# First transfers cut and reordered on two queues, and rows of ones written on the chip, in a two-layer attention and mixture-of-experts kernel

## The chip, the cores and the metric

The kernel runs on the 8 cores of one Trainium2 chip. Each core takes two of the 16 sequences and runs the same program on its own data; nothing is exchanged between cores. The time is the device time of the slowest core, in microseconds.

## The reference

Two decoder layers act on x (16 sequences of 128 tokens, width 128). Each layer is self-attention, cross-attention on a context of 128 tokens, then a mixture of 8 experts with two chosen per token; 16 heads of width 8. Cut to what matters:

```
def layer0(x, ctx):
    x = layernorm(x + mha(x, x))            # with biases on q, k, v, o
    x = layernorm(x + mha(x, ctx))
    return layernorm(x + moe(x))            # relu experts, top 2 of 8, softmax gates
def layer1(x, ctx, m_self, m_cross):
    x = x + mha(rmsnorm(x), mask=m_self)    # no biases, masked
    x = x + mha(rmsnorm(x), ctx, mask=m_cross)
    return x + shared(rmsnorm(x)) + moe(rmsnorm(x))   # silu experts plus one shared expert
out = layer1(layer0(x, ctx), ctx, mask0, mask1)
```

## The kernel before, in words

A core's two sequences are called batches 0 and 1. Attention runs in four stages (self and cross of each layer); the experts of a layer follow its cross-attention. All engines follow one handwritten order, the string ORDER: it lists pieces such as `kproj.0.0` (batch 0, stage 0), and each engine takes its own kinds of pieces from it, in this order, and waits on semaphores where a piece needs another engine's result. An engine that waits holds everything behind it in its own list.

Stage 0 of a batch begins with `kproj` on TensorE (L351 keys, L354 values) and `qproj` (L365 queries), from the input XF and the first weights WA0. ScalarE then evicts the keys with a mask and a bias (piece kh, tile KHM, L598) and the queries (qh, qf, L611). VectorE makes the remainder AB of the keys (ab, L711), copies values (va, L737), spreads queries (qa, L742) and half of the keys over the heads (ka, L727, tile A); POOL spreads the other half (kc, L1010) and makes KB (kb, L1031) and the queries' low part. The score matmuls of a first pass (s1, L390) give row maxima (L748), which come back transposed as a shift (nt, L414; sc on ScalarE, L622; sd on VectorE, L772) and enter the second pass (s2, L442 and L444), whose result goes through exp (L631) to the value matmul.

The upper half of KB (64 partitions) holds constant rows: in partition p the block c is all ones where p mod 32 is c, otherwise zero. They multiply the shift in the second pass. The kernel before brings them from memory by two transfers issued on POOL (L1063); the first second-pass matmul of each batch waits for both.

The constants stand in one tile CV: 24 columns of biases, norm weights and masks (`N_COLS`), then the identity matrix, the gate weights and the expert biases, 200 columns of 4 bytes in all. At its start ScalarE makes scaled biases CB from the bias columns (L583, L585) and a bf16 copy IDB of the identity (L588); IDB is read from stage 2 on only. KHM needs CB and a mask column. The fp32 identity is first read by the transpose L414.

SP issues all other transfers without waiting: first weights WA0 (384 KB), x_feat (XF, 128 KB), constants (CV, 100 KB), context, weights of stage 1, rows (RV), x_tok (Xin), then the experts' weights in the order of use. VectorE and POOL wait for CV before their first piece. POOL's piece x0 (residual_input, L1039 to L1044) needs RV and Xin and stands in its list between the keys of batch 0 and those of batch 1. TensorE runs WARM_UP matmuls on zeros (L537) before its first piece.

Of the kernel before, what the change touches and what calls it, by code (L numbers as in the profile page):

```python
# [39 lines left out]
NB = B // CORES  # L40
# [19 lines left out]
LO, CM, QM = N_COL, N_COL + 1, N_COL + 1 + CS  # L60
N_COLS = QM + JS

# [29 lines left out]
ka.0.0 qf.1.0 ql.0.0 kh.1.0 s1.0.0.0 s1.0.0.1 mx.0.0.0 s1.0.0.2 mx.0.0.1 s1.0.0.3 kb.0.0 nm.0.0.0  # L92
mx.0.0.2 nt.0.0.0 sc.0.0.0 sd.0.0.0 x0.0 mx.0.0.3 s2.0.0.0 nm.0.0.1 ab.1.0 s2.0.0.1 ex.0.0.0
ka.1.0 kc.1.0 va.1.0 nt.0.0.1 av.0.0.0 sd.0.0.1 sc.0.0.1 kb.1.0 ex.0.0.1 qa.1.0 s2.0.0.2 s2.0.0.3
# [50 lines left out]
"""  # L145
WARM_UP = 8

# [6 lines left out]

def two_layers(nc, x_tok, x_feat, ctx_feat, masks, att_w, w1_0, w2_0, w1_1, w2_1, rows, consts, b2, ones,
               out):
    ctx = ExitStack()
    with ctx:
# [7 lines left out]
        def sem(name):  # L166
            return ctx.enter_context(nc.semaphore(name))
# [79 lines left out]
        def banks(name):  # L247
# [62 lines left out]
        @block.sync  # L310
        def _(sp):
            sp.dma_start(WA[0][:], att_w[0]).then_inc(att_in[0], 16)
            sp.dma_start(XF[:], x_feat).then_inc(x_in, 16)
            sp.dma_start(CV[:], consts).then_inc(const_in, 16)
            sp.dma_start(CF[:], ctx_feat).then_inc(c_in, 16)
            sp.dma_start(WA[1][:], att_w[1]).then_inc(att_in[1], 16)
            sp.dma_start(RV[:], bass.AP(rows.tensor, 0, [[0, 128], [1, N_ROWS]]))\
                .then_inc(rows_in, 16)
            sp.dma_start(Xin[:], x_tok).then_inc(t_in, 16)
            sp.dma_start(B2[:], b2).then_inc(b2_in, 16)  # L320
            for e in range(NE):
# [12 lines left out]
            for b in range(NB):  # L334
                sp.wait_ge(out_done[b], 16)

        @block.tensor
        def _(pe):
            def kproj(b, st):

                pe.wait_ge(att_in[st], 16)
                if st == 0:
                    pe.wait_ge(x_in, 16)
                elif st % 2:
                    pe.wait_ge(c_in, 16)

                    pe.wait_ge(ot1[b], st)
                else:
                    pe.wait_ge(xt[b], 3)
                for a in range(2):  # L350
                    i = pe.matmul(SC[0][b][:, a * S:(a + 1) * S], WA[st][:, KW + a * D:KW + (a + 1) * D],  # L351
                                  kv_of(b, st), start=True, stop=True)
                i.then_inc(kp[b], 1)
                pe.matmul(SC[1][b][:, 0:D], kv_of(b, st), WA[st][:, VO:VO + D], start=True,  # L354
                          stop=True).then_inc(vp[b], 1)

            def qproj(b, st):
                pe.wait_ge(att_in[st], 16)
                if st == 0:
                    pe.wait_ge(x_in, 16)  # L360
                else:

                    pe.wait_ge(xt[b], (0, 1, 3, 4)[st])
                for a in range(2):
                    i = pe.matmul(TB[b][:, a * S:(a + 1) * S], WA[st][:, QW + a * D:QW + (a + 1) * D],  # L365
                                  x_of(b, st), start=True, stop=True)
                i.then_inc(qp[b], 1)

            def scores1(b, st, g):

                a, j = divmod(g, JS)
                if g == 0:
# [629 lines left out]
        def _(pool):  # L1002
# [152 lines left out]
```

## Time and profile before

| what | value |
|---|---|
| median of 3 runs | 165.44 us (164.53 to 166.44) |
| the profiled execution's own time | 165.26 us |
| spans of its cores | 157.0 to 163.1 us |
| core 0: span, mean granted TensorE clock | 163.1 us, 0.937 |
| core 7: span, mean granted TensorE clock | 157.0 us, 1.000 |
| page of core 6: PE, PEld, DVE, ACT, POOL busy | 87%, 73%, 64%, 47%, 30% |

Engines: PE is TensorE, PEld its weight loads, DVE VectorE, ACT ScalarE, POOL GpSimd, SPq the transfer issue of SyncE. A row of the timeline has start (us from the first instruction of that core), busy time, engine, line, operation, output<-input, shapes, a count (xN, of merged neighbours), and in brackets the idle time of that engine before it and what ended it. A row of the chain has shares of the span by engine and line. A transfer row has the size in KB and the median time from issue to landing in us. A row of groups has total busy time and mean ns of one. A row of stretches has the stretch, its length, the busy time of PE, PEld, DVE, ACT, POOL with their counts, the granted clock of TensorE (1.00 is 2.4 GHz, 0.50 is 1.2 GHz; a value between is a mean over both), the share of busy transfer engines, and GB/s. The page shows core 6; the rows are of core 0, where nothing else is said.

### The profile page before, as it was taken

What the parts mean: (1) busy time and instruction counts of PE and PEld (TensorE: products, weight loads), DVE (VectorE), ACT (ScalarE), POOL (GpSimd) and SP (SyncE); (2) the same over time, 40 slices, a digit from 0 to 9 for tenths busy, and PEclk for the clock granted to TensorE, in tenths of its full rate; (3) what the DMA queues carried; (4) which work ended last, traced back from release to release, by engine and by line L of the source; (5) the groups of instructions that cost most, each with busy time, mean ns of one, the idle gap of its engine ahead of it and who ended that gap; (6) DMA issues with size and microseconds to landing.
All of it is one profiled execution on the core that took longest, in us unless ns stands there. A gap on an engine that the chain in (4) does not pass through costs nothing.

```text
span 162.7 us, 3341 instructions; the slowest of 8 cores (157.0 to 163.1 us)
## 1 busy us (share of the span) xinstructions
PE 142.1 (87%) x1184; PEld 118.6 (73%) x1184; DVE 104.5 (64%) x319; ACT 76.2 (47%) x209; POOL 48.8 (30%) x95
## 2 busy tenths in 40 slices
PE   7805898956988999999999966899799999999994
PEld 2702577644756899999988645587458899999993
DVE  0017978498596753573668599974786765667463
ACT  3064345744636665665564543538406532514430
POOL 7009750864723003010541169601750000000000
PEclk9995579998699999999999999999959999999999
DMA  4999999999710000000000000000000000000001
GB/s 134 185 264 292 288 373 267 309 364 333 256 46 0 0 4 0 0 4 0 0 6 0 0 2 0 4 0 0 4 0 0 0 6 0 0 0 4 0 0 32
DMA packets 6943, 12.93 MB, mean 79 GB/s; under 512 B 776, under 2 KB 1552, under 8 KB 6928
## 3 DMA queue, kind: packets, MB, share of 16 engines
q1 hardware_dynamic: 6640, 12.20, 24.4%
q0 software_dynamic: 288, 0.52, 1.7%
q8 instruction: 9, 0.15, 0.4%
q14 instruction: 6, 0.05, 0.1%
HBM read 12.60 MB, written 0.13 MB: 78 GB/s over the span
## 4 chain that ended last, share of the span: by engine, by line
PE 72%; DVE 15%; DMA 5%; issue 4%; ACT 2%; SPq 0%; POOL 0%; DVEq 0%
PE SC L500 19%; PE TB L520 10%; PE OB L520 9%; DVE MX L748 6%; PE SC L442 5%; DMA CV<-consts 5%; PE SC L444 5%; PE SC L390 3%; PE OB L455 3%; PE SC L439 3%; PE TB L467 2%; PE SC L389 2%; PE SC L455 2%; PE TB L365 1%; PE OB L481 1%
## 5 line engine op out<-in xcount | busy, mean ns | idle before, releaser
L631 ACT ACTIVATE PT<-SC 128x512 f32<-128x512 f32 x32 | 18.9, 597 | 13.9 <-PE SC L444 13.3
L1049 POOL TENSOR_TENSOR RD<-RE,EXPN 128x1 f32<-128x1 f32 x12 | 6.6, 552 | 61.1 <-DVE RE L819 34.7
L442 PE MATMUL SC<-QA,A 128*128 128x256 f32 x64 | 22.5, 370 | 2.2 <-DVE QB L772 1.6
L667 ACT ACTIVATE HT<-SC,CV 128x128 f32<-128x128 f32 x64 | 18.1, 368 | 10.6 <-PE SC L500 7.1
L390 PE MATMUL SC<-A,QA 128*128 128x512 f32 x24 | 13.7, 609 | 8.2 <-DVE A L727 6.4
L748 DVE TENSOR_REDUCE MX<-SC 128x4 f32<-128x512 f32 x24 | 16.1, 687 | 3.7 <-PE SC L390 3.3
L444 PE MATMUL SC<-QB,KB 128*128 128x256 f32 x64 | 18.4, 307 | 0.0
L500 PE MATMUL SC<-XT,W1b 128*128 128x128 f32 x144 | 18.1, 276 | 0.0
L1010 POOL TENSOR_SCALAR A<-AB,CV 128x256 fp32r<-128x256 f32 x24 | 11.9, 512 | 18.7 <-DVE AB L715 10.0
L500 PEld LDWEIGHTS SC<-XT,W1b 128*128 128x128 f32 x144 | 17.1, 192 | 0.4 <-issue 0.4
L672 ACT ACTIVATE HT<-SC 128x512 f32<-128x512 f32 x18 | 10.5, 597 | 14.3 <-PE TB L520 7.2
L933 DVE SCALAR_TENSOR_TENSOR HT<-HT,SC 128x512 f32<-128x512 f32 x18 | 12.2, 684 | 7.7 <-ACT HT L672 7.5
L500 PE MATMUL SC<-XT,W1a 128*128 128x128 f32 x128 | 16.9, 278 | 0.0
L442 PEld LDWEIGHTS SC<-QA,A 128*128 128x128 f32 x64 | 13.8, 215 | 4.0 <-issue 2.5
L500 PEld LDWEIGHTS SC<-XT,W1a 128*128 128x128 f32 x128 | 15.4, 192 | 0.5 <-issue 0.2
L444 PEld LDWEIGHTS SC<-QB,KB 128*128 128x128 f32 x64 | 13.8, 216 | 0.4
L390 PEld LDWEIGHTS SC<-A,QA 128*128 128x128 f32 x24 | 5.2, 231 | 10.0 <-DVE A L727 6.5
L742 DVE TENSOR_SCALAR QA<-QH,CV 128x256 fp32r<-128x256 f32 x16 | 9.9, 662 | 3.3 <-ACT QH L611 3.1
L520 PE MATMUL TB<-W2b,HT 128*128 128x128 f32 x80 | 10.6, 277 | 0.0
L520 PEld LDWEIGHTS TB<-W2b,HT 128*128 128x128 f32 x80 | 9.6, 192 | 0.2 <-issue 0.2
L711 DVE SCALAR_TENSOR_TENSOR AB<-SC,CV,KHM 128x128 fp32r<-128x128 f32 x8 | 2.4, 343 | 10.5 <-ACT KHM L598 10.5
L648 ACT ACTIVATE XT<-OB,CV 128x128 f32<-128x128 f32 x10 | 4.1, 406 | 10.8 <-PE OB L481 10.7
(142 smaller groups left out, 289.1 us busy)
## 6 DMA issues: line engine op xcount, KB each, us to landing
W1b<-w SPq DMA_DIRECT2D x9, 256.0 KB, 7.9
W2b<-w SPq DMA_DIRECT2D x9, 256.0 KB, 11.2
W1a<-w SPq DMA_DIRECT2D x8, 256.0 KB, 8.3
W2a<-w SPq DMA_DIRECT2D x8, 256.0 KB, 9.7
WA<-att_w SPq DMA_DIRECT2D x4, 384.0 KB, 11.3
RV<-rows SPq DMA_DIRECT2D x1, 548.0 KB, 11.1
KB<-ones POOLq DMA_DIRECT2D x2, 256.0 KB, 8.1
MI<-masks SPq DMA_DIRECT2D x1, 512.0 KB, 11.7
```

What stands on the lines that cost most here:

```text
L390: pe.matmul(o[:], QA[b][:, a, j, :], A[b][:, a], start=st < 2, stop=True, skip_group_check=True).then_inc(s1[b], 1)
L442: pe.matmul(half, A[b][:, a, 2 * c2 + cc, :], QA[b][:, a], start=st < 2, stop=False, skip_group_check=True)
L444: i = pe.matmul(half, KB[b][:, a, 2 * c2 + cc, :], QB[b][:, a], start=False, stop=True, skip_group_check=True)
L500: i = pe.matmul(SC[x % 2][b][:, c * S:(c + 1) * S], W1[l][:, e, c * 128:(c + 1) * 128], XT[(1, 4)[l]][b][:], start=True, stop=True)
L520: i = pe.matmul(y_bank(b, x), HT[x % 2][b][:, c, :], W2[l][:, e, c, :], start=c == 0, stop=c == HC - 1, skip_group_check=True)
L631: act.activation(PT[b][:, u, :], s2_bank(b, u)[:], ACT.Exp).then_inc(ex[b], 1)
L667: i = act.activation(HT[x % 2][b][:, c, :], SC[x % 2][b][:, c * S:(c + 1) * S], ACT.Relu, bias=B1[:, e, c:c + 1])
L672: act.activation(HT[x % 2][b][:].rearrange("p c t -> p (c t)"), SC[x % 2][b][:], ACT.Tanh, scale=0.5).then_inc(th[b], 1)
L742: i = dve.tensor_scalar(QA[b][:, :, j, :], QH[b][:], col(QM + j), None, ALU.mult)
L748: dve.tensor_reduce(MX[b][:, a, j, :], s1_bank(b, g)[:].rearrange("p (c k) -> p c k", c=CS), AX.X, ALU.max).then_inc(mx[b], 1)
L933: dve.scalar_tensor_tensor(HT[x % 2][b][:].rearrange("p c t -> p (c t)"), HT[x % 2][b][:].rearrange("p c t -> p (c t)"), 1.0, SC[x % 2][b] ...
L1010: i = pool.tensor_scalar(A[b][:, :, c, :], AB[b][:], col(CM + c), 1.0, ALU.mult, ALU.mult)
```

## The change

The constants are split: the columns of biases and masks, with four new columns SM (1 where p mod 32 is i), 28 in all, go first, on ScalarE's queue behind the input of batch 0; the rest goes on SP's queue. WA0 is split in keys and values (first on SP) and queries and output (second). The input of batch 1 is third on SP. The two transfers of ones are gone: VectorE writes KB's upper half of batch 0, POOL that of batch 1, each by a copy of the new columns broadcast along the tokens, ahead of its first piece. The copy IDB moves out of ScalarE's start into the new piece ib, behind sc.0.0.0. WARM_UP goes from 8 to 6. Two semaphores for keys and values (kp, vp) become one that counts twice.

```diff
-N_COLS = QM + JS
+SM = QM + JS
+N_COLS = SM + CS
-mx.0.0.2 nt.0.0.0 sc.0.0.0 sd.0.0.0 x0.0 ...
+mx.0.0.2 nt.0.0.0 sc.0.0.0 ib.0 sd.0.0.0 x0.0 ...
-WARM_UP = 8
+WARM_UP = 6
+        def shift_picks():
+            return CV[HALF:, SM:SM + CS].rearrange("p (o c u) -> p o c u", o=1, u=1)\
+                .broadcast_to((HALF, 2, CS, S))
 # SP
-            sp.dma_start(WA[0][:], att_w[0]).then_inc(att_in[0], 16)
-            sp.dma_start(XF[:], x_feat).then_inc(x_in, 16)
-            sp.dma_start(CV[:], consts).then_inc(const_in, 16)
+            sp.dma_start(WA[0][:, 0:QW], att_w[0][:, 0:QW]).then_inc(att_in[0], 16)
+            sp.dma_start(WA[0][:, QW:], att_w[0][:, QW:]).then_inc(wq_in, 16)
+            sp.dma_start(XF[:, 1], x_feat[:, 1]).then_inc(x_in[1], 16)
+            sp.dma_start(CV[:, N_COLS:], consts[:, N_COLS:]).then_inc(const_in, 16)
 # TensorE: qproj of stage 0 waits for wq_in; the first s2 of a batch:
-                    pe.wait_ge(ones_in, 32)
+                    if b:
+                        pe.wait_ge(c_one, 3)
+                    else:
+                        pe.wait_ge(c_warm, 2)
 # ScalarE
+            act.dma_start(XF[:, 0], x_feat[:, 0]).then_inc(x_in[0], 16)
+            act.dma_start(CV[:, 0:N_COLS], consts[:, 0:N_COLS]).then_inc(cols_in, 16)
             act.wait_ge(c_one, 1)
             act.activation(CB[:], EXPN[:].broadcast_to((128, 8)), ACT.Exp).then_inc(c_act, 1)
-            act.wait_ge(const_in, 16)
+            act.wait_ge(cols_in, 16)
...
-            act.activation(IDB[:], ID, ACT.Copy).then_inc(c_idb, 1)
+            def mask_identity():
+                act.wait_ge(const_in, 16)
+                act.activation(IDB[:], ID, ACT.Copy).then_inc(c_act, 1)
 # VectorE
-            dve.wait_ge(const_in, 16)
+            dve.wait_ge(cols_in, 16)
+            dve.tensor_copy(KB[0][HALF:], shift_picks()).then_inc(c_warm, 1)
 # POOL
-            for b in range(NB):
-                pool.dma_start(KB[b][HALF:].rearrange("p a c t -> p a (c t)"),
-                               bass.AP(ones.tensor, 0, [[CS * S, HALF], [0, 2], [1, CS * S]])
-                               .bitcast(F32R)).then_inc(ones_in, 16)
...
-            pool.wait_ge(const_in, 16)
+            pool.wait_ge(cols_in, 16)
+            pool.tensor_copy(KB[1][HALF:], shift_picks()).then_inc(c_one, 1)
+            pool.wait_ge(c_one, 3)
```

## Rows read from the trace of the kernel before

**Rows 1.** The page's chain of waits that ended last, by line.

```profile
PE SC L500 19%; PE TB L520 10%; PE OB L520 9%; DVE MX L748 6%; PE SC L442 5%; DMA CV<-consts 5%; PE SC L444 5%; PE SC L390 3%; PE OB L455 3%; PE SC L439 3%; PE TB L467 2%; PE SC L389 2%; PE SC L455 2%; PE TB L365 1%; PE OB L481 1%
```

**Rows 2.** Spans and mean granted clock of four cores.

```profile
core 0: 163.1 us, clock 0.937
...
core 3: 158.3 us, clock 0.968
...
core 6: 162.7 us, clock 0.948
core 7: 157.0 us, clock 1.000
```

**Rows 3.** Timeline of core 0, 0 to 22 us.

```profile
0.73 1.28 ACT L578 ACT_TABLE_LOAD   x1 [0.73 <-PEq L1148]
0.98 3.59 PE L537 MATMUL SC<-WARM 128*128 128x512 bf16 x8 [0.98 <-DVE WARM L701]
1.17 0.42 SPq L313 DMA_DIRECT2D XF<-x_feat  x1
1.24 1.42 POOL L1063 DMA_DIRECT2D KB<-ones  x2 [0.80 <-POOLq L1148]
4.41 1.06 PE L351 MATMUL SC<-XF,WA 128*128 128x128 f32 x4
...
8.81 0.30 ACT L583 ACTIVATE CB<-CV 128x2 f32<-128x2 f32 x1 [5.80 <-DMA CV<-consts]
...
9.51 0.31 ACT L588 ACTIVATE IDB<-CV 128x128 bf16<-128x128 f32 x1
9.73 0.79 ACT L598 ACTIVATE KHM<-SC,CB,CV 128x128 fp32r<-128x128 f32 x2
...
10.65 0.61 DVE L711 SCALAR_TENSOR_TENSOR AB<-SC,CV,KHM 128x128 fp32r<-128x128 f32 x2 [9.73 <-ACT KHM L598]
...
12.94 1.22 PE L390 MATMUL SC<-A,QA 128*128 128x512 f32 x2 [5.67 <-DVE A L727]
...
21.43 1.09 PE L390 MATMUL SC<-A,QA 128*128 128x512 f32 x2
```

**Rows 4.** Timelines of cores 3, 6 and 7: each core's first KHM.

```profile
6.72 0.79 ACT L598 ACTIVATE KHM<-SC,CB,CV 128x128 fp32r<-128x128 f32 x2
...
10.54 0.79 ACT L598 ACTIVATE KHM<-SC,CB,CV 128x128 fp32r<-128x128 f32 x2
...
7.02 0.79 ACT L598 ACTIVATE KHM<-SC,CB,CV 128x128 fp32r<-128x128 f32 x2
```

**Rows 5.** Transfers of core 0: size, median us from issue to landing.

```profile
KB<-ones POOLq DMA_DIRECT2D x2, 256.0 KB, 7.3
...
XF<-x_feat SPq DMA_DIRECT2D x1, 128.0 KB, 3.1
...
out<-X SPq DMA_DIRECT2D x2, 64.0 KB, 1.6
CV<-consts SPq DMA_DIRECT2D x1, 100.0 KB, 7.1
```

**Rows 6.** Groups of VectorE and POOL over core 0's span: total us, mean ns.

```profile
L727 DVE TENSOR_SCALAR A<-AB,CV 128x256 fp32r<-128x256 f32 x8 | 3.5, 477 | 0.1
...
L1031 POOL TENSOR_SCALAR KB<-A 64x1024 fp32r<-64x1024 f32 x8 | 8.6, 1070 | 0.6 <-POOL A L1010 0.3
```

**Rows 7.** Timeline of core 7: first projection, first scores, POOL's residual input.

```profile
5.69 1.19 PE L351 MATMUL SC<-XF,WA 128*128 128x128 f32 x4 [1.12 <-DMA XF<-x_feat]
...
10.94 0.73 PE L390 MATMUL SC<-A,QA 128*128 128x512 f32 x2 [1.29 <-DVE A L727]
...
14.42 0.46 POOL L1039 TENSOR_TENSOR BS<-RV 128x128 f32<-128x128 f32 x1 [1.81 <-DMA Xin<-x_tok]
...
16.13 0.96 POOL L1010 TENSOR_SCALAR A<-AB,CV 128x256 fp32r<-128x256 f32 x2
```

**Rows 8.** Busy time, granted clock and GB/s of core 0, 8 to 24 us.

```profile
8.00:24.00 16.00, 10.23 (x59) 6.61 (x60) 11.14 (x26) 7.75 (x24) 9.28 (x16) 0.68 0.94 283
```

More of the change, by code:

```diff
@@ L92 @@
 ka.0.0 qf.1.0 ql.0.0 kh.1.0 s1.0.0.0 s1.0.0.1 mx.0.0.0 s1.0.0.2 mx.0.0.1 s1.0.0.3 kb.0.0 nm.0.0.0
-mx.0.0.2 nt.0.0.0 sc.0.0.0 sd.0.0.0 x0.0 mx.0.0.3 s2.0.0.0 nm.0.0.1 ab.1.0 s2.0.0.1 ex.0.0.0
+mx.0.0.2 nt.0.0.0 sc.0.0.0 ib.0 sd.0.0.0 x0.0 mx.0.0.3 s2.0.0.0 nm.0.0.1 ab.1.0 s2.0.0.1 ex.0.0.0
 ka.1.0 kc.1.0 va.1.0 nt.0.0.1 av.0.0.0 sd.0.0.1 sc.0.0.1 kb.1.0 ex.0.0.1 qa.1.0 s2.0.0.2 s2.0.0.3
@@ L152, in pieces, with two_layers @@
         yield (int(numbers[0]), name, *map(int, numbers[1:]))
-def two_layers(nc, x_tok, x_feat, ctx_feat, masks, att_w, w1_0, w2_0, w1_1, w2_1, rows, consts, b2, ones,
-               out):
+def two_layers(nc, x_tok, x_feat, ctx_feat, masks, att_w, w1_0, w2_0, w1_1, w2_1, rows, consts, b2, out):
     ctx = ExitStack()
@@ L252, in two_layers @@
         TB = banks("TB")
-        x_in, c_in, m_in, t_in = sem("x_in"), sem("c_in"), sem("m_in"), sem("t_in")
-        const_in, rows_in, b2_in, ones_in = map(sem, ("const_in", "rows_in", "b2_in", "ones_in"))
+        x_in, c_in, m_in, t_in, wq_in = sig("x_in"), *map(sem, ("c_in", "m_in", "t_in", "wq_in"))
+        cols_in, const_in, rows_in, b2_in = map(sem, ("cols_in", "const_in", "rows_in", "b2_in"))
         att_in = [sem(f"att_in{st}") for st in range(STAGES)]
@@ L259, in two_layers @@
         out_done = sig("out_done")
-        c_warm, c_one, c_idb, c_act, c_bias, c_mask, c_floor, x0 = map(
-            sem, ("c_warm", "c_one", "c_idb", "c_act", "c_bias", "c_mask", "c_floor", "x0"))
-        (kp, vp, kh, ab, ka, kc, va, kb, qp, qh, qf, qa, qm, ql, s1, mx, nm, ca, nt, sc, sd, wz, ce, cw, s2,
+        c_warm, c_one, c_act, c_bias, c_mask, c_floor, x0 = map(
+            sem, ("c_warm", "c_one", "c_act", "c_bias", "c_mask", "c_floor", "x0"))
+        (kp, kh, ab, ka, kc, va, kb, qp, qh, qf, qa, qm, ql, s1, mx, nm, ca, nt, sc, sd, wz, ce, cw, s2,
          ex, av, ot0, ot1, tk, rs, an, hb, at_, op, ln, re, rd, yn, fm, xt, yg, xg) = map(sig, (
-             "kp vp kh ab ka kc va kb qp qh qf qa qm ql s1 mx nm ca nt sc sd wz ce cw s2 "
+             "kp kh ab ka kc va kb qp qh qf qa qm ql s1 mx nm ca nt sc sd wz ce cw s2 "
              "ex av ot0 ot1 tk rs an hb at op ln re rd yn fm xt yg xg").split())
@@ L342, in kproj @@
                 if st == 0:
-                    pe.wait_ge(x_in, 16)
+                    pe.wait_ge(x_in[b], 16)
                 elif st % 2:
@@ L354, in kproj @@
                 pe.matmul(SC[1][b][:, 0:D], kv_of(b, st), WA[st][:, VO:VO + D], start=True,
-                          stop=True).then_inc(vp[b], 1)
+                          stop=True).then_inc(kp[b], 1)
             def qproj(b, st):
-                pe.wait_ge(att_in[st], 16)
                 if st == 0:
-                    pe.wait_ge(x_in, 16)
+                    pe.wait_ge(wq_in, 16)
+                    pe.wait_ge(x_in[b], 16)
                 else:
+                    pe.wait_ge(att_in[st], 16)
                     pe.wait_ge(xt[b], (0, 1, 3, 4)[st])
@@ L381, in scores1 @@
                         pe.wait_ge(c_mask, 1)
-                        pe.wait_ge(c_idb, 1)
+                        pe.wait_ge(c_act, 6)
                 if g == 3:
@@ L587, in _ @@
             act.wait_ge(c_act, 5)
-            act.activation(IDB[:], ID, ACT.Copy).then_inc(c_idb, 1)
+            def mask_identity():
+                act.wait_ge(const_in, 16)
+                act.activation(IDB[:], ID, ACT.Copy).then_inc(c_act, 1)
             def keys_hi(b, st):
-                act.wait_ge(kp[b], st + 1)
+                act.wait_ge(kp[b], 2 * st + 1)
                 if st:
@@ L677, in _ @@
                     keys_hi(b, *of)
+                elif name == "ib":
+                    mask_identity()
                 elif name == "qh":
@@ L730, in values_bias @@
             def values_bias(b, st):
-                dve.wait_ge(vp[b], st + 1)
+                dve.wait_ge(kp[b], 2 * st + 2)
                 if st >= 2:
@@ L1113 @@
     picks = [p >= HALF] + [p % 32 // HD == i for i in range(CS)] + \
-        [p // 32 % JS == j for j in range(JS)]
+        [p // 32 % JS == j for j in range(JS)] + [p % 32 == i for i in range(CS)]
     in_cols = [p0(v) for v in COLS[:4]] + [p1(v) for v in COLS[4:]]
@@ L1131 @@
         "b2": p0("e_b2"),
-        "ones": np.repeat((p[:HALF, None] % 32 == np.arange(CS)).astype(np.float32), S, 1)
-        .reshape(HALF, CS, S),
     }
@@ L1146 @@
     names = ["x_tok", "x_feat", "ctx_feat", "masks", "att_w", "w1_0", "w2_0", "w1_1", "w2_1",
-             "rows", "consts", "b2", "ones"]
+             "rows", "consts", "b2"]
     nc = bacc.Bacc("TRN2", target_bir_lowering=False, num_devices=1)
```

## The prediction

> **What bounds the kernel now.** I read four views: the chain of waits, the cores' spans, the timeline of the first 22 us, and the transfers. In the chain [rows 1] most is TensorE work of the later stages, but one entry is no work at all: the transfer of the constants CV, 5% of the span and the only transfer among the large entries. It lies at the very start. On core 0 [rows 3] TensorE starts the first projection at 4.41 us, right behind its warm-up, so weights and input have landed by then. ScalarE can't touch the result: its four bias preparations (L583/L585) wait for CV until 8.81, the identity copy (L588) follows, and the first key eviction (KHM, L598) starts at 9.73. VectorE starts on the keys at 10.65, TensorE's first score matmul comes at 12.94 after 5.67 us of nothing.
>
> Does this start set the end? The eight cores run the same program and differ mainly in when CV landed. KHM starts at 9.73 us on core 0, 6.72 on core 3, 10.54 on core 6, 7.02 on core 7 [rows 3, 4]; the spans are 163.1, 158.3, 162.7, 157.0 [rows 2]. Span minus KHM start is 153.4, 151.6, 152.2, 150.0. So nearly every microsecond of a late KHM is found again in the span: **the end follows the start**, and the rest is worth about 150 to 153.4 us, whatever the start was. No later transfer cuts in, or the early cores would have been held.
>
> The remainder differs by clock. In the stretch 8 to 24 us core 0 was granted 0.68 of TensorE's full clock on average [rows 8], core 7 1.000 through the whole span [rows 2], thus core 0 spent a good part at 1.2 GHz. Core 0's TensorE had sat idle 5.67 us before its first score matmul, core 7's 1.29 [rows 3, 7].
>
> **The change, part by part.** The sum is made on core 0 of the profiled execution: span 163.1, time 165.26, so 2.16 us around the span, taken as unchanged. That time is 0.18 under the median of 165.44, which I neglect.
>
> *Transfers moved.* The bias and mask columns become a transfer of their own: 28 columns, 112 bytes in each of 128 rows, 14 KB, second on ScalarE's queue behind half of the input (64 KB). An issue takes 0.42 us and engines come to life at 0.73 [rows 3], so it is issued at about 1.17, as x_feat was on SP. When does it land? The trace has no small row. Bounds: the quickest transfer of all, the output, 1.6 us; CV itself, 7.1 us [rows 5]. Nearest is x_feat: the same place (second on its queue), 3.1 us, although 384 KB stood ahead of it where now 64 KB stands. I take 3.1, landing 1.17 + 3.1 = 4.3 against 8.81: **-4.5 us** (bounds -6.0 and -0.5). CV stood third behind 512 KB, and 256 KB for each of two ones-transfers on POOL's queue ran beside it [rows 5]; these are gone. The trace has no comparison without them, so I give their absence no term of its own.
>
> The row shows 800-byte rows of CV (100 KB over 128 rows) at 7.1 us; the new ones are shorter. The Trainium skill, "DMA: Bandwidth & Descriptors", section Specifications, speaks against this: full rate needs at least 512 bytes, and below that the engines read, modify and write. By the rule the columns would lie nearer to CV's 7.1 than to x_feat's 3.1, and the term would shrink towards -0.5; by the row it is -4.5. No transfer here tells how much it is for 112 bytes.
>
> ScalarE's two issues hold its sequencer until about 1.6; the table load (1.28) then ends at 2.9, the first Exp at 3.1: before 4.3, so hidden. SP has one issue more in front of CF, the next weights, rows and x_tok: +0.42 us each. The key and value half of the first weights (192 KB, first on SP) replaces 384 KB, which had landed by 4.4. The query half is second, the other batch's input third; both should land about where the whole did. The first projection then needs warm-up's end and 192 KB. Six warm-up matmuls instead of eight end at 0.98 + 3.59 x 6/8 = 3.7 [rows 3]. Starting between 3.7 and 4.4, and taking 1.06 for the keys' matmuls [rows 3], the projection gives the keys at 4.8 to 5.4, level with the bias preparations (4.3 + 0.7 = 5.0). No further loss beside the columns.
>
> *Identity copy moved* behind the first shift copy: KHM follows the bias preparations directly. It was issued at 9.51, KHM at 9.73 [rows 3]: **-0.2**. In its new place, 0.31 us lies in ScalarE's wait for the first second-pass scores; the exp queued behind it doesn't start later. It waits for the remaining constants; came they late, it would hold that exp and so the values. All of CV had landed by 8.81 behind more, and before the first scores (8 to 9 by the sum below) nothing asks for them.
>
> *Ones written on the chip.* POOL loses 1.42 us of issue [rows 3], so its memsets end that much earlier. VectorE gets a copy of 64 x 1024 ahead of the first keys (L711), which queues behind it. Price: four times a 256-wide multiply, 4 x 0.48 = 1.9 us, is the upper end; half of POOL's 1.07 for the same 64 x 1024, 0.5 us, the lower [rows 6]. I take 1.1, near the row of the same shape. The cover is the bias preparations and KHM: from CV's landing to L711 are 10.65 - 8.81 - 0.22 = 1.6 us. So **0**, and at most +0.3; without that cover it would be all of 1.1. POOL does the other batch's copy for 1.07 from 4.3; its first key work follows L711 by about 0.8, at 6.7 or later: 0.
>
> *What is late next.* POOL works in order: after the first batch's pieces comes residual_input, which needs rows and x_tok, and behind that batch 1's keys (L1010), for which batch 1's first score matmul waits. On core 7 POOL was held for x_tok until 14.42, and L1010 began at 16.13, 1.7 us later [rows 7]. L1010 takes 1.0 [rows 7]. On core 0 batch 1's scores came at 21.43, 11.7 after KHM [rows 3]; with KHM at 5.0 that is 16.7. With x_tok as late as 14.42 L1010 ends at 17.1: +0.4, and with the clock up more, at most the 1.81 that core 7's POOL waited. But 512 KB less is in front of x_tok, at core 0's 283 GB/s [rows 8] 1.8 us, minus 0.42 for the added issue: 13.0. I take **0**.
>
> *Clock at the start.* On core 7 the input came late, TensorE paused 1.1 us after warm-up, and the first score matmul came 10.94 - 7.02 = 3.92 after KHM instead of 12.94 - 9.73 = 3.21 on core 0 [rows 3, 4, 7]: slow projections. With two warm-ups fewer a pause before the projections is likelier on every core. Bounds 0 and +0.7; I take **+0.5**.
>
> *Clock afterwards.* The pause before the first score matmul falls from 5.7 us to some 2, like core 7's 1.29. If the clock then stays up as on core 7: 153.4 - 150.0 = 3.4 us at the most. Core 3, with a start almost as early, kept 151.6: 1.8 less. Since the slowest of eight cores counts, I take **-0.5** (bounds 0 and -3.4).
>
> Sum: -4.5 - 0.2 + 0 + 0 + 0.5 - 0.5 = -4.7 us; span 158.4, **time 160.6 us**.
>
> **Rivals.**
> 1. *ScalarE's queue starts late.* If the table load stays in front of the issues (it now stands first, at 0.73 [rows 3]), everything on that queue moves by 1.28: columns at 5.6, KHM at 6.3, or later if input and columns must take turns with the weights, up to 7.5. Gain 3.4 to 2.2: 161.9 to 163.1. For: two queues share the engines. Against: little is ahead. 15%.
> 2. *The clock stays up on all cores.* -3.4 instead of -0.5: 157.7. Against: core 3 started earlier than core 7 and still lost 1.6 more. 8%.
> 3. *The transfer is no earlier.* ScalarE's queue takes turns with SP's, as CV's transfer did with POOL's: landing 7.1 to 7.9 after issue, as CV's on cores 0 and 6 (issue at 8.81 - 7.1 = 1.7; on core 6 CV landed at 10.54 - 0.92 = 9.6), so at 8.3 to 9.1, KHM at 9.0 to 9.8: 164.5 to 165.3, within 1%. For: CV stood that long with only 512 KB ahead. Against: POOL's transfers are gone. 7%.
> 4. *Slower.* The same mechanism, taken further: on ScalarE's queue the 128 short rows are served only between SP's long rows. The place is the wait in front of the first bias preparation; it decides from a landing at 9.0 (8.81 + 0.22), each microsecond beyond costs one, and over 1% is lost from 10.7, 9.5 after issue. Price for 11.0: +2.0, 167.3. The latest CV of the cores shown lands 7.9 after issue, so it is beyond any row: 4%.
>
> **The numbers.** A kernel within 1% (163.8 to 167.1) can't be told from no change. Forecast 66%, rivals 15, 8, 7 and 4%. Faster 0.88: forecast, rivals 1 and 2, less 1 for rival 1's latest end; same 0.08, slower 0.04. The forecast's own range: landing of the columns 3.7 to 5.3 (-5.1 to -3.5), clock and POOL terms -1.5 to +1.0 around: 158.6 to 162.3. Down to 158.2 and up to 163.2 takes in rival 1 and leaves out most of 2, with 3 and 4: about 2 in 10.
>
> **What would show it.** On core 0: L583's successor starts at 4 to 5.3 with its wait for the columns still the releaser; KHM 0.7 behind; L711 waits for KHM and not for the new copy; the copy takes about 1.1; the first score matmul at 8 to 9; POOL's L1039 without a long wait for x_tok; spans of the cores closer together. The forecast is wrong if span minus KHM start grows beyond 153.4 (another wait took over), if the first weights or input land after the columns (then TensorE releases KHM), or if the columns land after 6.

## The result, and the profile after

| | before | after |
|---|---|---|
| median, measured together | 165.27 us (164.53 to 166.44, 4 runs) | 162.59 us (162.04 to 163.23, 4 runs) |
| ratio, 95% interval | | 0.989 (0.985 to 0.993) |
| profiled execution: time, slowest core | 165.26 us, core 0 | 163.23 us, core 0 |

The change makes the kernel 1.1% faster by the ratio (0.7 to 1.5%), 2.7 us by the medians. The forecast was 4.8 us. Executions in the slower state (the four cores of one die slower than the other four, at a lower clock, or a time over 1.5% above the fastest of the same kernel) are left out of all ratios but not of the medians, so that the upper end of some medians' spans (up to 178.81 us) stands for one of them, and the profiles of two experiments, CV uncut and the warm-up as before, are of executions left out in this way.

The cores of after: span and mean granted TensorE clock, to be read against [rows 2].

```profile
core 0: 161.1 us, clock 0.936
core 1: 157.2 us, clock 0.978
core 2: 156.7 us, clock 0.967
core 3: 157.3 us, clock 0.967
...
core 6: 158.5 us, clock 0.946
core 7: 159.9 us, clock 0.947
```

The order has changed. Before, the core with the late start took longest; now cores 0, 6 and 7, those with the lowest clock, take longest. Core 7, which kept its clock at 1.000 for the whole span before, is at 0.947 and 2.9 us slower.

The chain of waits by line, against [rows 1]: the constants' transfer falls from 5% (4% on core 0; [rows 1] is of core 6) to 2%, and it is still the only transfer named.

```profile
PE SC L510 20%; PE TB L530 10%; PE OB L530 9%; PE SC L452 5%; PE SC L454 5%; DVE MX L766 4%; PE SC L397 4%; PE OB L465 3%; PE SC L449 3%; DMA CV<-consts 2%; PE SC L465 2%; PE TB L477 2%; PE TB L372 2%; PE OB L491 2%; PE SC L396 2%
```

The timeline of after, core 0, first 13 us (rows as in [rows 3]):

```profile
0.72 0.40 ACTq L587 DMA_DIRECT2D XF<-x_feat  x1
...
1.16 0.45 ACTq L588 DMA_DIRECT2D CV<-consts  x1
...
1.64 1.28 ACT L590 ACT_TABLE_LOAD   x1 [1.64 <-PEq L1162]
...
3.87 1.19 PE L357 MATMUL SC<-XF,WA 128*128 128x128 f32 x4 [0.16 <-DMA XF<-x_feat]
...
4.89 0.30 ACT L595 ACTIVATE CB<-CV 128x2 f32<-128x2 f32 x1 [1.75 <-DMA CV<-consts]
4.96 0.69 DVE L722 CAST KB<-CV 64x1024 fp32r<-64x1024 f32 x1 [4.05 <-DMA CV<-consts]
5.00 1.56 POOL L1089 CAST KB<-CV 64x1024 fp32r<-64x1024 f32 x1 [2.56 <-DMA CV<-consts]
...
5.59 0.81 ACT L613 ACTIVATE KHM<-SC,CB,CV 128x128 fp32r<-128x128 f32 x2
...
6.43 0.61 DVE L729 SCALAR_TENSOR_TENSOR AB<-SC,CV,KHM 128x128 fp32r<-128x128 f32 x2 [0.78 <-ACT KHM L613]
...
8.72 0.74 PE L397 MATMUL SC<-A,QA 128*128 128x512 f32 x2 [1.05 <-DVE A L745]
...
12.03 0.31 ACT L603 ACTIVATE IDB<-CV 128x128 bf16<-128x128 f32 x1
12.18 0.46 POOL L1057 TENSOR_TENSOR BS<-RV 128x128 f32<-128x128 f32 x1 [0.89 <-DMA Xin<-x_tok]
```

The start went nearly as forecast: the columns release ScalarE at 4.89 instead of 8.81, KHM starts at 5.59 instead of 9.73, the first scores at 8.72 instead of 12.94, and TensorE's pause ahead of them is 1.05 us instead of 5.67. So 4.1 us are won by 5.59, and only 2.0 us of span are left at the end. A table over all eight cores, worked out from the two traces, shows where the rest went ("remainder" is span minus KHM's start):

| core | KHM before | remainder before | clock before | KHM after | remainder after | clock after |
|---|---|---|---|---|---|---|
| 0 | 9.73 | 153.4 | 0.937 | 5.59 | 155.5 | 0.936 |
| 1 | 8.13 | 151.8 | 0.968 | 5.08 | 152.1 | 0.978 |
| 2 | 10.43 | 151.8 | 0.947 | 5.28 | 151.4 | 0.967 |
| 3 | 6.72 | 151.6 | 0.968 | 6.05 | 151.2 | 0.967 |
| 4 | 8.86 | 152.0 | 0.958 | 5.08 | 153.2 | 0.978 |
| 5 | 9.27 | 153.0 | 0.947 | 5.84 | 152.1 | 0.989 |
| 6 | 10.54 | 152.1 | 0.948 | 5.70 | 152.8 | 0.946 |
| 7 | 7.02 | 150.0 | 1.000 | 5.79 | 154.1 | 0.947 |
| mean | 8.84 | 152.0 | | 5.55 | 152.8 | |

KHM moved by 3.3 us on the mean core and its spread shrank from 3.8 to 1.0 us. Had every core kept its remainder of before, the largest span would be 5.59 + 153.4 = 159.0. It is 161.1, because the remainder grew on core 0 by 2.1. One line of the trace dates this growth: ScalarE's writes of the normalised x (XT), ten per core, with the first and the last start. Before, core 0:

```profile
L648 ACT ACTIVATE XT<-OB,CV x10: 367/378/478, 30.1 to 138.2; 128x128 f32<-128x128 f32 x10
```

After, core 0, and in the next fence after, core 1:

```profile
L663 ACT ACTIVATE XT<-OB,CV x10: 367/377/477, 26.6 to 136.2; 128x128 f32<-128x128 f32 x10
```

```profile
L663 ACT ACTIVATE XT<-OB,CV x10: 367/377/477, 26.3 to 132.2; 128x128 f32<-128x128 f32 x10
```

From KHM to the first of them core 0 takes 21.0 us (20.4 before), from the first to the last 109.6 (108.1 before), and from the last to the end 24.9, as before. Core 1 of after takes 105.9 for the same ten: 3.7 us between two cores that start 0.5 us apart and run the same program. The stretches of the trace say what differs, columns as in [rows 8]. Before, core 0:

```profile
30.00:34.00 4.00, 2.13 (x33) 1.49 (x25) 2.35 (x5) 2.05 (x7) 3.83 (x7) 1.00 1.02 356
34.00:42.00 8.00, 6.40 (x36) 5.48 (x34) 5.89 (x19) 4.40 (x11) 4.40 (x10) 0.83 1.00 325
...
95.00:103.00 8.00, 5.93 (x21) 4.13 (x22) 6.82 (x20) 1.57 (x5) 6.96 (x11) 0.65 0.01 3
```

After, core 0:

```profile
28.00:30.00 2.00, 0.40 (x4) 0.16 (x2) 1.41 (x2) 1.07 (x4) 1.96 (x3) 1.00 0.92 284
30.00:34.00 4.00, 3.79 (x14) 3.10 (x14) 2.60 (x8) 1.17 (x3) 0.93 (x2) 0.57 0.97 278
...
38.00:42.00 4.00, 4.00 (x45) 2.94 (x43) 2.13 (x4) 2.41 (x7) 2.85 (x5) 0.65 1.00 328
...
95.00:102.00 7.00, 5.92 (x22) 4.66 (x22) 5.10 (x14) 1.92 (x6) 6.45 (x12) 0.53 0.01 2
```

After, core 1:

```profile
28.00:30.00 2.00, 0.21 (x3) 0.12 (x2) 1.67 (x3) 0.80 (x4) 1.89 (x3) 1.00 0.85 270
30.00:34.00 4.00, 2.62 (x16) 2.06 (x17) 3.71 (x11) 1.44 (x4) 1.24 (x3) 1.00 1.01 334
...
38.00:42.00 4.00, 2.92 (x22) 1.46 (x18) 3.62 (x9) 1.17 (x5) 2.29 (x4) 1.00 1.01 337
...
95.00:102.00 7.00, 6.27 (x65) 4.36 (x63) 5.91 (x13) 3.81 (x9) 4.16 (x8) 1.00 0.01 2
```

In 30 to 34 core 0 of after needs 3.79 us of TensorE for 14 matmuls, at 0.57 of the full clock, so mostly at 1.2 GHz; core 1 needs 2.62 us for 16, at 2.4 GHz. Ahead of that stretch TensorE had paused on both (0.40 and 0.21 us of work in 28 to 30), and only core 0 lost the clock. Core 0 of before had low stretches too, near 40 and near 100 us, but none in 30 to 34: that one is new. So the reading to be tested: **the start became shorter about as forecast, and a part of the gain was given back because stretches at 1.2 GHz now fall on later work of TensorE**, on some cores and not on others.

It is their place that differs and not their amount. By span and mean granted clock, core 0 spent 20.5 us at 1.2 GHz before and 20.6 after (an estimate: twice the missing share of the clock, times the span). The first such stretch of core 0, before and after:

```profile
12.00:22.00 10.00, 8.23 (x32) 5.62 (x32) 8.06 (x17) 4.15 (x11) 8.72 (x16) 0.50 0.99 284
```

```profile
14.00:20.00 6.00, 5.45 (x44) 3.43 (x44) 4.57 (x9) 2.18 (x5) 3.59 (x6) 0.50 0.88 225
```

The work came forward by 4.1 us and the end of this stretch by 2.0: in the trace it ends at 22.3 us before and at 20.3 after, which is 12.6 and 14.7 us behind KHM. The 16 cores of the two traces agree. From KHM to the first XT, core 7 of before, without such a stretch, takes 19.1 us; the ten cores on which it ends by 12.9 us behind KHM take 19.8 to 20.4; the five on which it ends at 13.6 or later (one of before, four of after) take 21.0 to 21.3. From the first to the third XT, the cores with no such stretch take 19.4 and 19.5 us, those with one 20.0 to 20.6, and those with two (cores 0 and 7 of after) 21.5 and 21.4. From the third to the fifth XT (25.4) and from the last to the end (25.0) all cores of both kernels are equal. Core 5 of after counts among the ten: its mean clock of 0.989 is too high, as its second-pass matmuls (L454) take 0.41 us until 16.6 us and 0.28 from 16.9 on, although the granted clock shows 1.00 there.

### The profile page after: what moved, and what is told of

Read it like the earlier page. It is cut to its first block, busy times and chain, and to the rows that moved or that the text cites. A ratio compares the mean times of both kernels' runs of the same rounds, so it can differ in the third digit from the quotient of the medians.

```text
span 161.1 us, 3342 instructions; the slowest of 8 cores (156.7 to 161.1 us)
## 1 busy us (share of the span) xinstructions
PE 144.2 (90%) x1182; PEld 120.7 (75%) x1182; DVE 105.4 (65%) x320; ACT 76.5 (47%) x209; POOL 49.0 (30%) x94
## 4 chain that ended last, share of the span: by engine, by line
PE 77%; DVE 13%; issue 4%; DMA 2%; ACT 2%; POOL 0%; ACTq 0%
PE SC L510 20%; PE TB L530 10%; PE OB L530 9%; PE SC L452 5%; PE SC L454 5%; DVE MX L766 4%; PE SC L397 4%; PE OB L465 3%; PE SC L449 3%; DMA CV<-consts 2%; PE SC L465 2%; PE TB L477 2%; PE TB L372 2%; PE OB L491 2%; PE SC L396 2%
## 5 line engine op out<-in xcount | busy, mean ns | idle before, releaser
L454 PE MATMUL SC<-QB,KB 128*128 128x256 f32 x64 | 18.4, 308 | 0.0
L510 PE MATMUL SC<-XT,W1a 128*128 128x128 f32 x128 | 16.9, 278 | 0.0
L397 PE MATMUL SC<-A,QA 128*128 128x512 f32 x24 | 13.2, 587 | 3.2 <-issue 1.8
L454 PEld LDWEIGHTS SC<-QB,KB 128*128 128x128 f32 x64 | 13.9, 216 | 0.5
L760 DVE TENSOR_SCALAR QA<-QH,CV 128x256 fp32r<-128x256 f32 x16 | 9.1, 610 | 3.5 <-ACT QH L626 3.1
L968 DVE SCALAR_TENSOR_TENSOR X<-OB,G,X 128x128 f32<-128x128 f32 x16 | 5.5, 349 | 5.4 <-PE OB L530 4.8
L637 ACT ACTIVATE QB<-TB 32x128 fp32r<-32x128 f32 x16 | 4.3, 268 | 9.6 <-PE TB L421 9.3
## 6 DMA issues: line engine op xcount, KB each, us to landing
MI<-masks SPq DMA_DIRECT2D x1, 512.0 KB, 12.6
```

What stands on the lines that cost most here:

```text
L397: pe.matmul(o[:], QA[b][:, a, j, :], A[b][:, a], start=st < 2, stop=True, skip_group_check=True).then_inc(s1[b], 1)
L454: i = pe.matmul(half, KB[b][:, a, 2 * c2 + cc, :], QB[b][:, a], start=False, stop=True, skip_group_check=True)
L510: i = pe.matmul(SC[x % 2][b][:, c * S:(c + 1) * S], W1[l][:, e, c * 128:(c + 1) * 128], XT[(1, 4)[l]][b][:], start=True, stop=True)
L760: i = dve.tensor_scalar(QA[b][:, :, j, :], QH[b][:], col(QM + j), None, ALU.mult)
```

## The experiments

Two questions. What brought the columns early: their *place* (short, second on a queue of their own), or the *company* (the transfers of ones on POOL's queue are gone)? And is it the *clock* that takes the rest of the gain, or another wait?

**Only the place.** The changed kernel, with the ones brought by transfers again and no copies.

```diff
-            dve.tensor_copy(KB[0][HALF:], shift_picks()).then_inc(c_warm, 1)
-            pool.tensor_copy(KB[1][HALF:], shift_picks()).then_inc(c_one, 1)
+            for b in range(NB):
+                pool.dma_start(KB[b][HALF:]..., bass.AP(ones.tensor, ...)).then_inc(ones_in, 16)
```

> The changed kernel with the two ones-transfers back on POOL's queue and without the copies on VectorE and POOL. Theory 'place': CV was late because it stood third behind 512 KB; then the columns still land near 4.9 us, first KHM near 5.6 on core 0, time as the changed kernel, about 162.6. Rival 'company': CV was late because POOL's two transfers shared the engines with it; then the columns land at 6 to 8, KHM at 7 to 9 on the slowest cores, time 164 to 165.

Measured: 162.58 us (161.73 to 163.71, 9 runs), ratio 0.9895 (0.9855 to 0.9934); mean KHM 5.74, mean remainder 152.6. Its transfers (core 3, its slowest):

```profile
RV<-rows SPq DMA_DIRECT2D x1, 548.0 KB, 11.2
KB<-ones POOLq DMA_DIRECT2D x2, 256.0 KB, 7.9
...
CV<-consts SPq DMA_DIRECT2D x1, 88.0 KB, 8.8
...
XF<-x_feat SPq DMA_DIRECT2D x1, 64.0 KB, 6.6
CV<-consts ACTq DMA_DIRECT2D x1, 14.0 KB, 3.1
```

The columns land 3.1 us after issue with the ones in flight (3.8 on the mean of the eight cores, against 3.7 in after). The ones do delay what stands later: the other half of x_feat takes 6.6, the rest of CV 8.8, the rows 11.2 (means over the cores 5.8, 8.0 and 10.8); without them it is 3.6, 4.8 and 8.2 (means 3.8, 4.4 and 8.1), as the transfers of after, core 0, show:

```profile
RV<-rows SPq DMA_DIRECT2D x1, 548.0 KB, 8.2
...
CV<-consts SPq DMA_DIRECT2D x1, 88.0 KB, 4.8
XF<-x_feat ACTq DMA_DIRECT2D x1, 64.0 KB, 3.0
XF<-x_feat SPq DMA_DIRECT2D x1, 64.0 KB, 3.6
CV<-consts ACTq DMA_DIRECT2D x1, 14.0 KB, 3.7
```

**Only the company.** The kernel before, with the ones written on the chip; CV whole (102 KB), third on SP.

```diff
             dve.wait_ge(const_in, 16)
+            dve.tensor_copy(KB[0][HALF:], shift_picks()).then_inc(c_warm, 1)
-            for b in range(NB):
-                pool.dma_start(KB[b][HALF:]..., bass.AP(ones.tensor, ...)).then_inc(ones_in, 16)
+            pool.tensor_copy(KB[1][HALF:], shift_picks()).then_inc(c_one, 1)
```

> The kernel before with one edit: ones written on the chip by the two copies, the two ones-transfers gone; CV whole and third on SP as before. Theory 'place': CV still lands at 7 to 9 us, KHM at 8 to 10, time about 165. Rival 'company': CV lands at 5 to 6 on all cores, KHM at 6 to 7, time 162.5 to 163.5, that is most of the change's gain from this part alone.

Measured: 162.64 us (161.88 to 163.68, 4 runs), ratio 0.9891 (0.9809 to 0.9974); mean KHM 6.60 (5.63 to 7.30), mean remainder 152.9. Core 5, its slowest:

```profile
CV<-consts SPq DMA_DIRECT2D x1, 102.0 KB, 4.2
```

The same transfer in the same place took 7.1 us [rows 5] beside the ones; core by core that was 4.1 to 7.9, mean 6.3, and is now 2.9 to 4.7, mean 4.0. So either part alone removes most of the wait, KHM at 5.7 or 6.6, and neither adds to the other in the time of the slowest core: three kernels at 0.9890 to 0.9895. On the mean core the two do add, as a table below shows. The remainder is over before's mean of 152.0 in both, as in after.

**One queue.** The changed kernel, with the input's first half and the columns second and third on SP.

```diff
             sp.dma_start(WA[0][:, 0:QW], att_w[0][:, 0:QW]).then_inc(att_in[0], 16)
+            sp.dma_start(XF[:, 0], x_feat[:, 0]).then_inc(x_in[0], 16)
+            sp.dma_start(CV[:, 0:N_COLS], consts[:, 0:N_COLS]).then_inc(cols_in, 16)
-            act.dma_start(XF[:, 0], x_feat[:, 0]).then_inc(x_in[0], 16)
-            act.dma_start(CV[:, 0:N_COLS], consts[:, 0:N_COLS]).then_inc(cols_in, 16)
```

> The changed kernel with batch 0's input and the columns moved from ScalarE's queue to SP's, second and third behind the key and value weights. If the second queue only saves issue time: columns issued at 1.6 instead of 1.16, landing about 5.3, KHM about 6.0, query weights one or two issues later; time up by 0.3 to 0.6, about 163. If two queues are served side by side and that is what brings the columns early: landing 6 or later, time 163.5 to 164.5.

Measured: 162.81 us (162.14 to 163.23, 4 runs), ratio 0.9893 (0.9831 to 0.9956); mean KHM 6.03. On the mean of the cores the columns land 3.7 us after issue, as in after: the second queue only lets them be issued one place earlier, worth 0.5 us of KHM and nothing that the time shows. The Trainium skill, "DMA: Bandwidth & Descriptors", section Issuing engines are not separate DMA queues, has both queues served by the same engines; the two landing times agree.

**CV uncut.** The changed kernel, with all of CV (102 KB, rows of 816 bytes) second on ScalarE's queue.

```diff
-            act.dma_start(CV[:, 0:N_COLS], consts[:, 0:N_COLS]).then_inc(cols_in, 16)
+            act.dma_start(CV[:], consts).then_inc(cols_in, 16)
```

> The changed kernel with CV uncut, 204 columns in rows of 816 bytes (102 KB), second on ScalarE's queue, in place of 28 columns in rows of 112 bytes. If short rows are slow (the Trainium skill, DMA: Bandwidth & Descriptors, Specifications: under 512 bytes), CV lands no later than the columns did, 4.4 to 5.3, in spite of 7 times the bytes, time as the changed kernel or under it. If bytes decide, it lands 0.4 to 1 later, KHM at 6 to 6.5, time 163 to 163.5.

Measured: 163.34 us (160.68 to 178.81, 4 runs, three of them left out), no ratio, so the time tells nothing; mean KHM 6.21. Core 6, its slowest:

```profile
CV<-consts ACTq DMA_DIRECT2D x1, 102.0 KB, 4.9
XF<-x_feat ACTq DMA_DIRECT2D x1, 64.0 KB, 3.9
```

Seven times the bytes in longer rows take 1.2 us more here than the columns on core 0 of after, and 0.7 more on the mean core (4.3 against 3.7). The short rows cost nothing that would make up for their fewer bytes.

**Warm-up as before.** `WARM_UP = 8` in the changed kernel.

> The changed kernel with eight warm-up matmuls again instead of six. If a pause after the warm-up costs the projections their clock (my +0.5): the first scores follow KHM closer on the cores that started at 1.2 GHz (cores 4, 5, 7), spans shorter by up to 0.5, time 162 to 162.5. If not: the two extra matmuls only hold the first projection from 3.9 to 4.4, KHM unchanged, time 162.6 to 163.

Measured: 161.99 us (161.50 to 164.03, 4 runs), ratio 0.9835 (0.9775 to 0.9894); mean KHM 5.63. Its interval overlaps after's: inconclusive. The first scores do not follow KHM closer (3.4 us on the mean core, as in after).

**The clock held up.** Matmuls of the warm-up tile (zeros) are put where TensorE pauses. They write to a bank that nothing reads before it is overwritten, so nothing of the computation changes and nothing else is left out. `fl.b.st.n` in ORDER stands for n of them:

```diff
+            def fill(b, st, n):
+                if st:
+                    pe.wait_ge(ab[b], st + 1)
+                o = SC[0][b] if st else OB[1]
+                for _ in range(n):
+                    pe.matmul(o[:], WARM[:, 0, :], WARM[:].broadcast_to((128, 4, D)), ...)
-... kh.1.0 s1.0.0.0 ... nt.0.0.0 sc.0.0.0 ... av.0.0.0 sd.0.0.1 ...
+... kh.1.0 fl.0.0.4 s1.0.0.0 ... fl.0.0.3 nt.0.0.0 fl.0.0.2 sc.0.0.0 ... av.0.0.0 fl.0.0.2 sd.0.0.1 ...
-... nr.1.0 s1.0.1.0 ...
+... nr.1.0 fl.0.1.6 s1.0.1.0 ...
```

The first pair of lines (stage 0) alone, the second (stage 1) alone, and both:

> The changed kernel with 11 more matmuls on zeros (128 x 512, like the warm-up) on TensorE in the pauses of stage 0: 4 before the first scores, 3 and 2 around the first transpose of the shift, 2 before the third second-pass group; they write a bank that nothing reads. Theory 'clock': the start's gain is partly given back because stretches at 1.2 GHz fall on later, denser TensorE work; with the pauses filled the clock falls less before 20 us, the stretch from KHM to the first normalisation shrinks from a mean of 20.6 us to under 20, KHM to end from 152.8 to about 152, time 161.5 to 162. Rival 'order': VectorE's fixed order holds batch 1's start at 11.6 after KHM whatever the clock is; then nothing changes or the fillers cost 0.3 to 1, time 162.6 to 163.5.

> The changed kernel with the 6 matmuls before the first scores of stage 1 alone. Theory 'clock': low stretches before 20 us stay, those at 30 to 41 us go on most cores; KHM to end 151.5 to 152, time 161 to 161.7. Rival 'order': 162.6 or more.

> As f1_fill_stage0, and 6 more such matmuls in the pause of 1.8 us before the first scores of stage 1 (about 28 us), where no transfer and no engine's result is late but TensorE is idle. Theory 'clock': the second stretch at 1.2 GHz, 30 to 41 us, goes as well on most cores; KHM to end near 150.5 to 151, time 160 to 161, all cores near core 7 of the kernel before (150.0 at full clock). Rival 'order': no shorter than f1_fill_stage0, 162.6 to 164.

| | median | ratio | mean KHM | mean remainder |
|---|---|---|---|---|
| after | 162.59 | 0.989 (0.985 to 0.993) | 5.55 | 152.8 |
| stage 0 | 161.75 (160.23 to 175.54, 6 runs) | 0.9800 (0.9741 to 0.9858) | 5.62 | 152.4 |
| stage 1 | 160.74 (160.49 to 161.82, 6 runs) | 0.9784 (0.9737 to 0.9830) | 5.52 | 152.1 |
| both | 159.92 (159.69 to 160.63, 6 runs) | 0.9733 (0.9688 to 0.9779) | 5.61 | 151.2 |

KHM doesn't move and the remainder shrinks. The stretches of core 0 with both:

```profile
28.00:30.00 2.00, 1.60 (x9) 0.62 (x7) 1.51 (x3) 0.97 (x4) 1.90 (x4) 1.00 0.99 351
30.00:34.00 4.00, 2.50 (x15) 1.96 (x15) 3.69 (x13) 1.44 (x4) 1.29 (x3) 1.00 1.01 358
...
95.00:102.00 7.00, 6.98 (x42) 5.20 (x41) 5.38 (x12) 3.38 (x9) 4.35 (x8) 0.80 0.01 2
```

The pause at 28 us is filled (1.60 us of work instead of 0.40), and the stretch behind it runs at 2.4 GHz: 2.50 us for 15 matmuls instead of 3.79 for 14. Useless work on the engine with the most to do makes the kernel 1.6% faster (0.989 to 0.9733, intervals apart).

**The kernel before, held up.** Is this worth the same without the change? The kernel before with the same fillers, and more in its longer first pause (`fl.0.0.8`, and six that wait for KHM, ahead of s1.0.0.0).

> The kernel before with the same fillers in the same pauses as f2_fill_both; its long pause before the first scores gets 14 instead of 4, 6 of them behind the first key eviction. If the fillers only restore the clock and the change's own gain lies at the start, this kernel keeps its late KHM (7 to 10.5 us) with KHM to end near 151 to 152: slowest span 161 to 162.5, time 163 to 164.5, that is 3 to 4 above f2_fill_both. If the fillers alone make that gain and the change adds nothing, time 160 to 161.

Measured: 164.16 us (163.69 to 178.46, 12 runs), ratio 0.9903 (0.9873 to 0.9933); mean KHM 8.97, mean remainder 152.1. The same for each part of the change alone:

> p1_ones_back (transfers moved, ones still brought by POOL's two transfers) with the fillers of f2_fill_both. At equal clock only the start counts: KHM was 5.74 on average there against 5.55 with the whole change, so 159.9 to 160.5. If POOL's transfers hold something later (x_tok, batch 1's input), 160.5 to 161.5.

> p2_only_ones (the kernel before with the ones written on the chip, CV whole and third on SP) with the fillers of f2_fill_both. KHM was 6.60 on average, 1.05 later than with the whole change: at equal clock 160.7 to 161.5. If the second part of the change is worth nothing even then: 159.7 to 160.3.

Place alone: 162.21 us (161.64 to 164.12, 6 runs), ratio 0.9782 (0.9738 to 0.9825), mean KHM 6.09. Company alone: 160.87 us (160.63 to 162.19, 6 runs), ratio 0.9725 (0.9679 to 0.9772), mean KHM 6.35.

With fillers on both sides the change goes from 0.9903 to 0.9733, which is 1.7% or 2.8 us by the ratios, and 4.2 us by the medians (164.16 to 159.92, not measured together); company alone against before, both filled and measured together, 3.3 us. The kernel before itself has medians from 164.63 to 165.68 in the four series of measurements, so up to 1 us of such a difference of medians can come from the series. Without them it was 1.1%. The fillers are worth 1.0% to the kernel before and 1.6% to the changed one: so the clock takes a part of the change, though 0.6% is only some 1 us and the four intervals leave room around it. The place alone gives less here, and core 6 of it shows why. Waits for it, first 20 us (what waited for what: us in total, times, longest):

```profile
PE TB L374 <- DMA XF<-x_feat: 3.2, 1, 3.2
```

and its timeline:

```profile
4.90 0.81 ACT L623 ACTIVATE KHM<-SC,CB,CV 128x128 fp32r<-128x128 f32 x2
...
9.25 1.19 PE L374 MATMUL TB<-XF,WA 128*128 128x128 f32 x4 [3.17 <-DMA XF<-x_feat]
...
12.87 1.15 PE L399 MATMUL SC<-A,QA 128*128 128x512 f32 x2
```

KHM is at 4.90, earlier than on any core of after, yet the first scores come at 12.87: ahead of them in TensorE's list stand batch 1's queries, whose half of x_feat, delayed by the ones, landed at 9.25. So the company is needed for what follows the columns. How much that is in the time stays open, between 0.8 us by the ratios and 2.3 by the medians (1.6 on the mean core, by the table below).

**A third pause filled.** Both fillers and five more ahead of s1.1.2.0, at about 90 us.

```diff
-... rs.0.2 s1.1.2.0 ...
+... rs.0.2 fl.1.2.5 s1.1.2.0 ...
```

> f2_fill_both and 5 more matmuls on zeros in TensorE's pause of 1.35 us before batch 1's first scores of stage 2 (about 90 us). Two cores of f2_fill_both still fell to 1.2 GHz at 94 us for 3.4 us, one at 111 and one at 113. Theory 'clock': the stretches at 94 go, KHM to end at most 151.2 instead of 152.0, time 159.3 to 159.8. Otherwise as f2_fill_both, 159.9, or up to 0.3 more for the fillers.

Measured: 159.71 us (158.87 to 160.25, 6 runs), ratio 0.9632 (0.9586 to 0.9679); mean remainder 150.4, near the 150.0 of the one core of before that never lost its clock. Core 0's stretches:

```profile
30.00:42.00 12.00, 9.00 (x78) 6.17 (x77) 10.06 (x28) 6.11 (x16) 5.99 (x11) 1.00 1.02 343
95.00:103.00 8.00, 7.48 (x73) 5.51 (x72) 6.62 (x17) 3.29 (x8) 2.37 (x4) 1.00 0.00 0
```

Both stretches at 2.4 GHz, and no core of this trace falls to 1.2 GHz near 94 us. By its ratio this is the fastest version, 3.7% under the kernel before; against two pauses filled the ratio says 1.0% and the medians 0.1%, so the third pause's worth is not settled.

**What each filler shortened.** Means over the eight cores in us: the first three columns from the profiled execution, the last from the spans of all executions that enter the ratios (their number in brackets). From the third to the fifth XT (25.4) and from the last to the end (25.0) nothing changes anywhere.

| | KHM to first XT | first to third XT | fifth to last XT | span |
|---|---|---|---|---|
| before | 20.1 | 20.2 | 61.3 | 160.8 (34) |
| after | 20.7 | 20.4 | 61.4 | 158.3 (4) |
| stage 0 filled | 20.0 | 20.6 | 61.5 | 157.7 (4) |
| stage 1 filled | 20.7 | 19.6 | 61.4 | 157.6 (6) |
| both filled | 19.9 | 19.6 | 61.3 | 156.7 (6) |
| three filled | 19.3 | 19.7 | 61.0 | 156.4 (6) |
| before, filled | 20.4 | 19.9 | 61.5 | 160.3 (11) |
| place alone | 21.0 | 20.1 | 61.2 | 158.8 (9) |
| place alone, filled | 20.6 | 19.8 | 61.2 | 158.2 (5) |
| company alone | 20.3 | 20.5 | 61.7 | 159.2 (4) |
| company alone, filled | 20.3 | 19.7 | 61.4 | 157.9 (6) |

In the changed kernel the fillers of stage 0 shorten the way to the first XT, those of stage 1 the way from there to the third, and neither shortens the other's. Those of stage 1 do so in every pair (by 0.3 to 0.9); those of stage 0 by 0.7 and more in the changed kernel, by 0.3 with the place alone and not at all with the company alone or before. With fillers on both sides the mean span falls by 3.7 us where KHM falls by 3.4 (8.97 to 5.61); without them it falls by 2.5 where KHM falls by 3.3. So the whole gain of the start comes through where the pauses are filled, and some 0.8 us of it are given back where they are not. One limit: with two and with three pauses filled stage 0 is the same program and yet 0.6 us apart (19.9 and 19.3), so a difference of this size in stage 0 can be scatter, and a new wait as small as that is not ruled out there.

## Why the forecast missed

- **What bounds the start: right.** ScalarE waits for the columns (1.75 us, released by their transfer), and KHM follows them by 0.70.
- **Landing of the columns: right in kind, 0.6 too large.** 4.89 instead of 4.3, as they took 3.7 us and not 3.1: -3.9 instead of -4.5. On the mean core 14 KB in 112-byte rows took 3.7 us and 102 KB in 816-byte rows 4.3. The Trainium skill, "DMA: Bandwidth & Descriptors", section Specifications, has the full rate only from 512 bytes on. By these landings that did not decide here; whether the short rows cost something within the 3.7 us the runs don't show.
- **The absence of the ones, "no term of its own": missed.** It alone takes CV from 6.3 to 4.0 on the mean core. The sum didn't suffer, since both parts remove the same wait.
- **Identity copy -0.2, copies 0, table load behind the issues, x_tok: right.** IDB stands at 12.03 in ScalarE's wait. VectorE's copy took 0.69 (forecast 1.1), POOL's 1.56 (1.07); L729 waited for KHM and not for the copy. x_tok released POOL at 12.18 (13.0), after 0.89. Rival 1 fell: the table load starts at 1.64, behind both issues. That the measured 162.59 lies within its 161.9 to 163.1 is coincidence.
- **Clock at the start, +0.5: missed, -0.1.** From KHM to the first scores core 0 took 3.13 us, against 3.21. On cores 1, 4 and 5 it took 3.8 instead of 3.2, so the effect exists, but not on the core of the sum.
- **Clock afterwards, -0.5: missed, and it is the step that failed.** It was +2.1 on core 0, +0.8 on the mean core. The prediction took it that a shorter first pause could only help (bounds 0 to -3.4), and left the later pauses out. The low clock did not go; it fell on later work: core 0's first stretch ended 14.7 us behind KHM instead of 12.6, and one of the later pauses, at 28 us, was now followed by a stretch at 0.57 on core 0; core 7, the example of a clock that stays up, went from 1.000 to 0.947 and from a remainder of 150.0 to 154.1. The bound needed a positive side. The prediction's own test, a remainder over 153.4, was met: 155.5. The other possible reading of it, a new wait, is unlikely: the fillers take away no wait and shorten the mean remainder from 152.8 to 151.2, and from the first XT on cores without low clock take the same in both kernels (19.4 and 19.5, 25.4, 61.0, 25.0). Only ahead of the first XT a wait of some 0.6 us isn't ruled out. Why the stretches of low clock lie where they do stays open.
- **The stated range.** Its terms add up to 158.5 to 162.6 us, not 158.6 to 162.3; the slip changes no conclusion.

Sum on core 0: -3.9 - 0.2 - 0.1 + 2.2 = -2.0, the measured 163.1 to 161.1. The last term is from KHM and the first scores on: 161.1 - 8.72 = 152.4 against 163.1 - 12.94 = 150.2.

There was a second flaw in "the end follows the start". It held across cores that differed by 3.8 us in their start. Once all start within 1.0 us of each other, the slowest core is the one with the least luck in its clock, and a sum on one core no longer gives it.

## What to carry to other kernels

Where filling an engine's pauses raises its granted clock, as here, a wait removed moves the later pauses and the work that meets the low clock; price that with both signs, and look at the granted clock by stretch on several cores, not on the slowest alone. When a start-up wait is gone and the remainder grows, fill the pauses before busy stretches with matmuls on zeros, as a test first: here a short edit gave about as much as the change itself (162.59 to 159.92 us), and less on the kernel before (1.0%). For a transfer that must land first, look at what is in flight beside it as well as at its own place.

## What was not expected of the hardware

- Two cores with the same pause (0.40 and 0.21 us of work in 28 to 30) were granted 0.57 and 1.00 of the clock in the 4 us behind it. What decides between them the runs here don't show.
- Two transfers of 256 KB on POOL's queue held a transfer of 100 KB on SP's by 2.3 us on the mean core (6.3 against 4.0 for 102 KB without them; on two cores of before it still landed after 4.1 and 4.4), and a 64 KB one by 2.0 (5.8 against 3.8); the 14 KB one issued among the first was not held (3.8 and 3.7).
- The same 64 x 1024 broadcast copy took 0.69 us on VectorE and 1.56 on POOL, with the two running at once.
